# A fused graph block on one core: mix, edge table and last layer put in another order, a larger ring for indirect DMAs, and two token-expert units a turn

## The chip, the core and the metric
The kernel runs on one core of a Trainium2 chip. The metric is the device time of one execution in microseconds; the figure for the kernel before is the median of three runs. The engines are TensorE (PE in the rows; PEld its weight loads), VectorE (DVE), ScalarE (ACT), GpSimd (POOL) and SyncE (SP), which here only starts DMAs.

## What is computed
3125 nodes of 256 features, 50000 edges sorted by target.

```python
xn = layernorm(x)
x = x + gnn(xn, edges) + mix(xn)
x = x + moe(layernorm(x))

# gnn, three layers:
agg = segment_sum(h[src], dst)
z = (1 + eps) * h + agg
h = relu(layernorm(relu(z @ W1 + b1) @ W2 + b2 + h) * gamma + beta)

# mix: attention over the feature dimension (one 64x64 matrix a head),
# then a norm and an MLP 256 -> 768 -> 256 with gelu
x = x + xf;  h = gelu(norm(x) @ w_fc1 + b_fc1) @ w_fc2 + b_fc2;  return x + h

# moe: 8 experts, top 2 by a router, 256 -> 256 -> 256 with gelu
out = tokens + sum_e combine[:, e] * (gelu(tokens @ w1[e] + b1[e]) @ w2[e] + b2[e])
```

## The kernel before
Nodes and tokens are held in 25 tiles of 125 rows (`NT`, `P`). Everything lies in five areas of SBUF (`arena`, `rows_area`, `tokens`, `work`, `small`), from which named tiles are carved, and many share memory at different times. Each engine has its own written-out program, with semaphores between them. What sets the order of the work is a common list of **turns**: in turn n every engine does its part of what is due in turn n, always in the same sequence within a turn.

**Before the turns.** x is loaded and normalised; the attention is folded into one 256 x 256 matrix. Then comes the mix, as a software pipeline of `AHEAD` = 22 iterations: per iteration `mix_xf` of tile i (L731), `mix_hT` of i-2 (L741, a transpose), `mix_f1` of i-3 (L753, 12 matmuls of fc1, seen as 24 records), `mix_f2` of i-5 (L761, 6 matmuls of fc2, 12 records). VectorE does `mix_out`, `mix_norm`, `mix_pre` with its statistics, and `low`. Beside it VectorE counts the edges below each tile (`count_below`), `starts` makes from the counts the places where the tiles' edge windows begin (in the iteration after `T_WIN` = 13), SyncE then loads 25 windows of sources and 25 of targets (L520, L521), `convert` (L1231 and on) turns them into indices at the end of iteration 19 and `tables` makes doubled one-hot inputs of them at the end of iteration 21. The mix has 8 more steps, which run in turns 0 to 7.

**Table turns, 0 to 27.** The adjacency is made as a dense fp8 table of 25 x 25 blocks in `arena`: for source tile j, `rank` (L781, L783) finds each edge's rank, `permute` (L795) sorts, `places` (L1331) builds one-hots of 1024 columns in the tile `oh`, `count` (L808) multiplies them, ScalarE evicts (`evict`, L1793). Within a turn TensorE runs through g = 0 to 6 with `count(turn - 3, g)`, and at fixed g `rank`, `mix_f2` (g = 0), `mix_f1` (g = 2), `mix_hT` and `mix_xf` (g = 4), then the sums of layer 0 (`first_sums`, L827).

**Layers.** Layer 0's MLP of tile t is at turn t + 9. Layers 1 and 2 multiply the node rows (fp16 high and low part) with the whole table in 48 pieces (`PIECES`, `dense`, L851), one a turn from `AT[l]` on: a piece is a chunk of up to 4 target tiles, one half of the features and a quarter of the source tiles. Beside a turn's piece stand, by `SPREAD`, the MLP of a tile (`mlp1` L870 in its turn, `mlp2` L884 in the next), VectorE's `pre_ln`, `ln`, and in layer 2 the token's norm: `x2` (L1430) and `tok_n` (L1441) two turns after `mlp1`, `tok_T` (L912) three, the router's `tok_lg` (L923) four.

**Tokens.** The tiles form two groups (`TOKEN_GROUPS`). When a group's last tile has its logits, VectorE chooses the two experts (`choose`, L1451 to L1463), TensorE ranks the tokens by expert (`token_ranks`, L933 to L937), `place` makes the rows' new places. GpSimd scatters the token rows to DRAM by expert (`scatter`, L2049, two indirect DMAs a tile, two a turn), SyncE loads them in units of 128 rows of one expert, and per unit VectorE copies the expert's weights (`unit_w`, L1514), TensorE does `unit_T`, `unit_1`, `unit_2` (L948, L958, L969), 14 matmuls in all, VectorE adds the bias (`unit_y`, L1523), SyncE stores. There are 64 units, 35 of group 0 and 29 of group 1. Units are taken from turn `UNIT_AT` on, `UNITS_A_TURN` = 1 a turn, and all that are left in the last turn. After the second group's scatters GpSimd does 25 adds (`tok_acc`, L2055) and gathers the results back (`gather`, L2066, two a tile); VectorE combines them (L1541, L1542), group 0 beside group 1's units, group 1 at the end.

```python
AT = [0, NT + 6, NT + 6 + DENSE]           # DENSE = 48
FIRST = [[t + 9 for t in range(NT)]] + [[AT[l] + n for n in SPREAD] for l in (1, 2)]
UNIT_AT = AT[2] + DENSE + 2
UNITS_A_TURN = 1
TURNS = FIRST[2][NT - 1] + 7
```

Of the kernel before, what the change touches and what calls it, by code (L numbers as in the profile page):

```python
# [31 lines left out]
TOKEN_GROUPS = [14, 11]  # L32
# [7 lines left out]
def graph_block_kernel(nc, x, src, dst, gW1, gb1, gW2, gb2, geps, ggamma, gbeta,  # L40
# [11 lines left out]
    N, D = x.shape  # L52
# [34 lines left out]
    with ctx:  # L87
# [15 lines left out]
        HS = NT * D  # L103
# [56 lines left out]
        table = table8[:, 0:NT * NT * P].rearrange("p (j i d) -> p j i d", j=NT, i=NT)  # L160
# [9 lines left out]
        tTt = take(128, 3, KD, P)  # L170
# [4 lines left out]
        bebc = take(P, D)  # L175
        folded = carve(work, 3554)(P, 489, dt=i32)
# [26 lines left out]
        take = carve(arena, -(-EARLY * NT * P // 4), TABLE - 1)  # L203
# [49 lines left out]
        oh = take(128, 2, 8, 128, dt=fp16)  # L253
# [6 lines left out]
        wbase = take(128, NT * KW)  # L260
        wsf = take(128, NT * KW)
        wdf = take(128, NT * KW)
        wt1 = take(128, NT * KW)
        wt2 = take(128, NT * KW)
        valid = take(128, NT * KW)
        take = carve(arena, SCRATCH + 3 * NT * KW)
# [107 lines left out]
        PIECES += [[(c, f, a)] for c in range(2) for f in range(KD) for a in (2, 3)]  # L374
# [79 lines left out]
        T_WIN = 13  # L454
# [10 lines left out]
        def _(sp):  # L465
# [169 lines left out]
        def _(pe):  # L635
# [108 lines left out]
            def mix_f1(t):  # L744
                pe.wait_ge(m_hTs, t + 1)
                if t > AHEAD - 2:
                    pe.wait_ge(m_g, t)
                elif t >= 2:
                    pe.wait_ge(m_g, t - 1)
                for m in range(KF):  # L750
# [4 lines left out]

            def mix_f2(t):
                pe.wait_ge(m_g, t + 1)
                if t:
                    pe.wait_ge(m_out, t)
                for k in range(KF):  # L760
                    i = mm(bank[f2_bank(t)][0:P, 0:D], lhsT=gT[:, t % 2, k, :], rhs=fc2[:, k, :], start=(k == 0), stop=(k == KF - 1))  # L761
                i.then_inc(m_f2, 1)
# [49 lines left out]
            def first_sums(t, g):  # L812
# [12 lines left out]
                for i in range(g * NT // NG, (g + 1) * NT // NG):  # L825
                    for part in range(2):
                        ins = mm(bank[4 + f][:, 0:w * P], lhsT=HsA[:, i, part, f * 128:(f + 1) * 128],  # L827
                                 rhs=table[:, at:at + w, i, :],
# [1352 lines left out]
```

## Time and profile before

| | us |
|---|---|
| median of three runs | 1194.12 (1192.36 to 1194.68) |
| the profiled execution | 1191.61 |
| its span | 1189.7 |
| TensorE busy | 1014.9 (85%) |
| VectorE busy | 680.8 (57%) |
| GpSimd busy | 466.0 (39%) |
| ScalarE busy | 363.7 (31%) |
| mean granted TensorE clock | 0.937 of full |

Busy times are sums over the span; the stages have different limits, so they are read by stretch. A row of a timeline gives start and duration in microseconds, engine, line of the kernel, operation, what it writes and reads, how many instructions were merged, and in brackets how long the engine stood idle before it and what ended that. TensorE's clock has two levels, 1.2 and 2.4 GHz; "PEclk" gives the granted share of the higher one.

### The profile page before, as it was taken

The page shows a single profiled execution, that of the slowest core. Times are in us where ns is not written, and L with a number is a line of the kernel's source. Part 1 is how long each engine was busy: PE and PEld are TensorE (multiplying, and loading weights), DVE is VectorE, ACT ScalarE, POOL GpSimd, SP SyncE. Part 2 cuts the span into 40 slices and gives each one's busy share as a digit, 9 for nine tenths or more (in the row PEclk, how much of TensorE's full clock was granted, in tenths as well). Part 3 has the DMA queues.
Part 4 walks back from the last instruction along what each step waited for, and adds up shares of the span by engine and source line. Part 5 has one row for each costly group of instructions (what it writes and reads, how often), then busy time and mean ns, then how long its engine had stood idle before and what let it go on. Part 6 is the DMA issues. An engine that isn't in the chain of part 4 may idle for free.

```text
span 1189.7 us, 20585 instructions
## 1 busy us (share of the span) xinstructions
PE 1014.9 (85%) x7153; PEld 775.2 (65%) x7153; DVE 680.8 (57%) x1627; ACT 363.7 (31%) x1077; POOL 466.0 (39%) x649
## 2 busy tenths in 40 slices
PE   7999984769999999988999999999987858999830
PEld 5699873657888888854565567555555647888720
DVE  6555424577999999711575324156555454556632
ACT  3332230233455555622122222112121112444410
POOL 7266442210034434433242223133314653676635
PEclk9899996889999999999999999999998976999975
DMA  8300012000800000000400000300000242646634
GB/s 201 133 5 1 4 13 66 11 12 2 297 10 2 1 2 1 2 1 2 136 2 1 1 1 20 120 1 1 1 1 21 58 136 80 180 136 170 174 113 120
DMA packets 71706, 66.59 MB, mean 56 GB/s; under 512 B 26603, under 2 KB 67911, under 8 KB 71424
## 3 DMA queue, kind: packets, MB, share of 16 engines
q1 hardware_dynamic: 58800, 52.30, 14.8%
q0 software_dynamic: 12800, 12.92, 4.3%
q8 instruction: 61, 1.00, 0.3%
q14 instruction: 45, 0.37, 0.1%
HBM read 40.70 MB, written 32.78 MB: 62 GB/s over the span
## 4 chain that ended last, share of the span: by engine, by line
PE 57%; DVE 13%; POOL 10%; issue 9%; ACT 5%; SPq 3%; DMA 2%; POOLq 0%; DVEq 0%; ACTq 0%
PE bank L851 16%; PE bank L958 6%; PE bank L761 5%; PE bank L969 5%; PE bank L753 4%; PE bank L884 4%; PE bank L827 4%; PE bank L870 3%; DVE arena L1331 2%; PE bank L643 2%; POOL xs_rows L2049 2%; POOL arena L2066 1%; POOL work L2013 1%; DVE work L1368 1%; PE bank L731 1%
## 5 line engine op out<-in xcount | busy, mean ns | idle before, releaser
L827 PE MATMUL bank<-arena,HsA 125*128 125x250 fp8e4 (+1 forms) x1200 | 160.7, 275 | 0.0
L851 PE MATMUL bank<-arena,HsA 125*128 125x500 fp8e4 (+2 forms) x700 | 145.0, 359 | 0.0
L851 PE MATMUL bank<-arena,tokens 125*128 125x500 fp8e4 (+2 forms) x700 | 141.1, 352 | 0.0
L1931 POOL TENSOR_SCALAR small<-small 125x1 f32<-125x1 f32 x75 | 25.8, 345 | 282.3 <-DVE small L1374 181.0
L827 PEld LDWEIGHTS bank<-arena,HsA 125*128 125x128 f16 x1200 | 109.8, 97 | 15.3
L1793 ACT ACTIVATE arena<-bank 125x500 fp8e4<-125x500 f32 (+1 forms) x175 | 94.5, 551 | 81.1 <-PE bank L808 79.8
L1331 DVE TENSOR_TENSOR arena<-arena 128x1024 f16<-128x1024 f16 x150 | 108.0, 734 | 16.9 <-PE bank L808 16.9
L851 PEld LDWEIGHTS bank<-arena,HsA 125*128 125x128 f16 x700 | 69.0, 101 | 61.1 <-issue 2.9
L851 PEld LDWEIGHTS bank<-arena,tokens 125*128 125x128 f16 x700 | 67.3, 96 | 59.9 <-issue 0.4
L1368 DVE TENSOR_TENSOR work<-bank,rows_area 125x256 f32<-125x256 f32 x75 | 31.7, 423 | 126.1 <-PE bank L884 125.3
L1815 ACT ACTIVATE rows_area<-work 125x256 f32<-125x256 f32 x75 | 31.3, 417 | 198.5 <-DVE work L1384 157.1
L761 PE MATMUL bank<-arena 128*125 128x256 f32 x300 | 79.9, 421 | 11.6 <-DVE tokens L1227 11.6
L884 PE MATMUL bank<-work 128*125 128x256 f32 x300 | 79.6, 387 | 7.3 <-ACT work L1804 7.3
L2004 POOL TENSOR_TENSOR small<-small 125x1 f32<-125x1 f32 x50 | 28.3, 566 | 144.0 <-DVE small L1377 143.9
L958 PE MATMUL bank<-arena 128*128 128x128 f32 x512 | 73.1, 288 | 12.9 <-ACT arena L1844 6.9
L2066 POOL DMA_INDIRECT arena<-ys_rows,work x50 | 64.0, 1281 | 51.2 <-issue 32.0
L870 PE MATMUL bank<-zT,work 128*128 128x125 f32 x600 | 80.0, 277 | 0.0
L870 PEld LDWEIGHTS bank<-zT,work 128*128 128x128 f32 x600 | 76.8, 193 | 4.7
L808 PE MATMUL bank<-arena 128*128 128x125 f16 x625 | 62.7, 219 | 18.6 <-DVE arena L1331 14.0
L2049 POOL DMA_INDIRECT xs_rows<-tokens,work x50 | 65.1, 1303 | 33.8 <-issue 30.4
L761 PEld LDWEIGHTS bank<-arena 128*125 128x125 f32 x300 | 62.4, 211 | 23.4 <-issue 12.0
L958 PEld LDWEIGHTS bank<-arena 128*128 128x128 f32 x512 | 65.5, 200 | 18.6 <-ACT arena L1844 10.6
(259 smaller groups left out, 1848.2 us busy)
## 6 DMA issues: line engine op xcount, KB each, us to landing
arena<-xs_rows SPq DMA_DIRECT2D x64, 128.0 KB, 3.0
ys_rows<-arena SPq DMA_DIRECT2D x64, 128.0 KB, 2.9
xs_rows<-in_x SPq DMA_DIRECT2D x2, 3125.0 KB, 20.6
arena<-in_L_ffn_w SPq DMA_DIRECT2D x16, 256.0 KB, 3.7
h_rows<-rows_area SPq DMA_DIRECT2D x5, 625.0 KB
acc_rows<-tokens SPq DMA_DIRECT2D x5, 625.0 KB
tokens<-acc_rows SPq DMA_DIRECT2D x5, 625.0 KB
out_x<-rows_area SPq DMA_DIRECT2D x25, 125.0 KB
```

Source lines behind the costliest of these rows:

```text
L761: i = mm(bank[f2_bank(t)][0:P, 0:D], lhsT=gT[:, t % 2, k, :], rhs=fc2[:, k, :], start=(k == 0), stop=(k == KF - 1))
L808: i = mm(bank[2 + n % 2][:, tile_cols(ii)], lhsT=oh[:, n % 2, ii, :], rhs=oh[:, n % 2, 4 + ii, 0:P], start=True, stop=True)
L827: ins = mm(bank[4 + f][:, 0:w * P], lhsT=HsA[:, i, part, f * 128:(f + 1) * 128], rhs=table[:, at:at + w, i, :], start=(i == 0 and part == ...
L851: ins = mm(bank[b][:, 0:w * P], lhsT=hs_of(l)[:, i, part, f * 128:(f + 1) * 128], rhs=table[:, at:at + w, i, :], start=(i == 0 and part == ...
L870: i = mm(bank[6][:, tile_cols(m)], lhsT=W1[:, k, m * 128:(m + 1) * 128], rhs=zT[:, k, tile_cols(t)], start=(k == 0), stop=(k == KD - 1))
L884: i = mm(bank[7][0:P, 0:D], lhsT=tTs[:, n % 2, k, :], rhs=W2[:, k, :], start=(k == 0), stop=(k == KD - 1))
L958: i = mm(bank[1 + q % 2][:, m * 128:(m + 1) * 128], lhsT=wcur[:, q % 3, k * D + m * 128:k * D + (m + 1) * 128], rhs=xT[:, q % 2, k, :], st ...
L969: i = mm(bank[(3, 7)[q % 2]][:, 0:D], lhsT=gTe[:, q % 2, k, :], rhs=wcur[:, q % 3, (2 + k) * D:(3 + k) * D], start=(k == 0), stop=(k == KD ...
L1331: v.tensor_tensor(oh[:, n % 2, :, :].rearrange("p c (n w) -> p c n w", w=2), pairs(Vd[:, j % 2, 8 * g:8 * g + 8, :], 64), in_pairs(iota1, ...
L1793: a.activation(table[:, j, 4 * g:4 * g + w, :].rearrange("p i d -> p (i d)"), bank[2 + n % 2][0:P, 0:w * P], ACT.Copy, scale=0.125, satura ...
L2049: g.indirect_dma_start(out=xs_drams[n], out_offset=bass.IndirectOffsetOnAxis(ap=pos[:, k, t:t + 1], axis=0), in_=tok[:, t, :], in_offset=N ...
L2066: g.indirect_dma_start(out=yg[:, t % 4, k, :], out_offset=None, in_=ys_drams[n], in_offset=bass.IndirectOffsetOnAxis(ap=pos[:, k, t:t + 1] ...
```

## The change
- **Mix and windows.** Three counts an iteration from iteration 3 on, not two from 4; `T_WIN` 9, not 13; `convert` at the end of iteration 18, `tables` at the end of 20.
- **Turns 0 to 7.** `mix_f1` and `mix_f2` are cut in halves, which stand at g = 2, 3 and g = 0, 1; `rank` comes after the second half of `mix_f2`. `mix_xf` moves to g = 5, ScalarE's gelus follow half by half, VectorE's `mix_out` stands ahead of `ranks`.
- **Table.** The blocks of a source column j lie at slot (j - 4) mod 25; with that chunk 0 lies at the table's end. `oh` moves from `arena` to `work`, where it shares memory with `tTt`; `arena` gets smaller by 1130 words a partition, and three experts, not two, are loaded late: when layer 2's chunk 0 is done, not at layer 2's end. b2 and the unit areas wait for chunk 4.
- **Layers.** `AT` is 0, 28, 76 (0, 31, 79 before). The first two chunks take quarter 2 of all four (chunk, half) pairs and then quarter 3. `SPREAD` has tiles 0 to 5 and 8 to 11 in consecutive turns.
- **Tokens.** Groups of 13 and 12 tiles (33 and 31 units). `token_ranks` comes one turn after `choose`. Units from `AT[2]` + 49 on, two a turn; the first twelve stand in six turns, the rest in the last.
- **Ring.** `dynamic_dma_scratch_size` 8192, not 4096.

```diff
-TOKEN_GROUPS = [14, 11]
+TOKEN_GROUPS = [13, 12]
...
+        def table(j, n, i):
+            at = (j - CHUNKS[0]) % NT
+            return tables[:, at:at + n, i, :]
...
-        AT = [0, NT + 6, NT + 6 + DENSE]
+        AT = [0, NT + 3, NT + 3 + DENSE]
-        SPREAD = [8, 9, 11, 12, 14, 15, 17, 18, 20, 22, 24, 26, 28, 29, 31, 33, 36, 38, 40, 42, 44, 45, 46, 48, 49]
+        SPREAD = [10, 11, 12, 13, 14, 15, 17, 18, 20, 21, 22, 23, 28, 30, 32, 34, 36, 38, 40, 42, 44, 45, 46, 48, 49]
-        UNIT_AT = AT[2] + DENSE + 2
-        UNITS_A_TURN = 1
+        UNIT_AT = AT[2] + DENSE + 1
+        UNITS_A_TURN = 2
...
-        PIECES += [[(c, f, a)] for c in range(2) for f in range(KD) for a in (2, 3)]
+        PIECES += [[(c, f, a)] for a in (2, 3) for c in range(2) for f in range(KD)]
...
-        T_WIN = 13
+        T_WIN = 9
...
-            sp.wait_ge(d_mm, 2 * KD * NC)
+            sp.wait_ge(d_mm, KD * NC + KD)
             for e in range(X - LATE, X):
                 load_expert(e, e_late)
+            sp.wait_ge(d_mm, KD * NC + 5 * KD)
...
                 if q >= 2:
                     pe.wait_ge(u_y, q - 1)
-                else:
+                elif q == 1:
                     pe.wait_ge(l_pre, LWN)
...
-                    if g == 0 and turn < NT:
+                    if g < 2:
+                        mix(turn + AHEAD, (lambda t: half_f2(t, g), F2_LAG))
+                    if g == (1 if turn + AHEAD < MIX_TURNS else 0) and turn < NT:
                         rank(turn)
-                    if g == 0:
-                        mix(turn + AHEAD, (mix_f2, F2_LAG))
-                    if g == 2:
-                        mix(turn + AHEAD, (mix_f1, F1_LAG))
+                    if 2 <= g < 4:
+                        mix(turn + AHEAD, (lambda t: half_f1(t, g - 2), F1_LAG))
                     if g == 4:
-                        mix(turn + AHEAD, (mix_hT, HT_LAG), (mix_xf, 0))
+                        mix(turn + AHEAD, (mix_hT, HT_LAG))
+                    if g == 5:
+                        mix(turn + AHEAD, (mix_xf, 0))
...
+                for t in due(2, turn - 6):
+                    if group_end(t) is not None:
+                        token_ranks(group_end(t))
                 for t in due(2, turn - 3):
                     tok_T(t)
...
-                for t in due(2, turn - 5):
-                    if group_end(t) is not None:
-                        token_ranks(group_end(t))
...
-                if i >= 4:
-                    count_below(2)
-                if i == AHEAD - 3:
+                if i >= 3:
+                    count_below(3)
+                if i == AHEAD - 4:
                     convert()
-                if i == AHEAD - 1:
+                if i == AHEAD - 2:
                     tables()
...
-                    dve.wait_ge(d_mm, 2 * KD * NC)
-                if q == 1:
                     dve.wait_ge(e_late, 16 * 4 * LATE)
+                    dve.wait_ge(d_mm, KD * NC + 5 * KD)
...
-dynamic_dma_scratch_size=4096)
+dynamic_dma_scratch_size=8192)
```

TensorE's queue in turn 1, before: the rank (L781, L783), which waits for VectorE's `four_columns` (b_s4), stands ahead of fc2 (L761), fc1 (L753), the transpose (L741) and the xf product (L731).

```order
L781 MATMUL bank<-arena 128x476 [waits b_x,b_s4]
L783 MATMUL bank<-arena 128x448
L783 MATMUL bank<-arena 128x336
L783 MATMUL bank<-arena 128x224
L783 MATMUL bank<-arena 128x112
L761 MATMUL bank<-arena 125x256 [waits m_out,m_g]
L761 MATMUL bank<-arena 125x256 x5
L753 MATMUL bank<-arena 128x125 [waits m_g,m_hTs]
L753 MATMUL bank<-arena 128x125 x11
```

The same turn in the change (fc2 is L776, the rank L801 and L803, fc1 L763):

```order
L776 MATMUL bank<-arena 125x256 [waits m_out,m_g]
L776 MATMUL bank<-arena 125x256 x5
L801 MATMUL bank<-arena 128x476 [waits b_x,b_s4]
L803 MATMUL bank<-arena 128x448
L803 MATMUL bank<-arena 128x336
L803 MATMUL bank<-arena 128x224
L803 MATMUL bank<-arena 128x112
L763 MATMUL bank<-arena 128x125 [waits m_g,m_hTs]
L763 MATMUL bank<-arena 128x125 x11
```

The six matmuls of fc2 have moved ahead of the five of the rank; what they wait for is the same.

TensorE's queue where group 0's `token_ranks` stands (L933), before: behind the piece, the token transpose (L912) and `mlp2` (L884) of its own turn, and it waits for `choose` (r_M).

```order
L851 MATMUL bank<-arena,HsA 128x500 [waits l_lo]
L851 MATMUL bank<-arena,HsA 128x500 x11
L912 MATMUL bank<-ident,tokens 128x125 [waits t_lgs,t_Ts,t_t]
L912 MATMUL bank<-ident,tokens 128x125
L884 MATMUL bank<-work 125x256 [waits l_pre,l_re]
L884 MATMUL bank<-work 125x256
L933 MATMUL bank<-work 125x112 [waits r_M]
```

In the change (L871 the piece, L932 the transpose, L904 `mlp2`, L953 the ranks):

```order
L871 MATMUL bank<-arena,HsA 128x500 [waits l_lo]
L871 MATMUL bank<-arena,HsA 128x500 x11
L932 MATMUL bank<-ident,tokens 128x125 [waits t_lgs,t_Ts,t_t]
L932 MATMUL bank<-ident,tokens 128x125
L904 MATMUL bank<-work 125x256 [waits l_pre,l_re]
L904 MATMUL bank<-work 125x256
L871 MATMUL bank<-arena,HsA 128x500 [waits l_lo]
L871 MATMUL bank<-arena,HsA 128x500 x11
L953 MATMUL bank<-work 125x104 [waits r_M]
```

The next turn's piece now stands between `mlp2` and the ranks.

TensorE's queue at the first unit, before: `mlp2` of tile 24 (L884) and logits (L923) come ahead of unit 0's transpose (L948), which waits for its rows (u_ld0); the transpose of tile 23's tokens (L912) is behind it.

```order
L884 MATMUL bank<-work 125x256 [waits l_pre,l_re]
L884 MATMUL bank<-work 125x256
L923 MATMUL bank<-small,work 125x8 [waits t_lgs,t_Ts]
L923 MATMUL bank<-small,work 125x8
L948 MATMUL bank<-ident,arena 128x128 [waits a_add,u_ld0]
L948 MATMUL bank<-ident,arena 128x128
L912 MATMUL bank<-ident,tokens 128x125 [waits t_lgs,t_Ts,t_t]
```

In the change (L968 `unit_T`, L978 `unit_1`, L904 `mlp2`, L943 logits):

```order
L968 MATMUL bank<-ident,arena 128x128 [waits a_add,u_ld0]
L968 MATMUL bank<-ident,arena 128x128
L968 MATMUL bank<-ident,arena 128x128 [waits u_xT,u_ld1]
L968 MATMUL bank<-ident,arena 128x128
L978 MATMUL bank<-arena 128x128 [waits u_w,u_xT]
L978 MATMUL bank<-arena 128x128 x3
L904 MATMUL bank<-work 125x256 [waits l_pre,l_re]
L904 MATMUL bank<-work 125x256
```

Two units begin ahead of `mlp2` of tile 24, and ten more stand in the five turns up to the one in which VectorE chooses for group 1.

## Rows read from the trace of the kernel before

**Rows 1.** Stretches: us, busy of each engine (instructions), granted clock, DMA share, GB/s.
```profile
210.00:240.00 30.00, 20.42 (x146) 16.94 (x144) 16.79 (x37) 6.75 (x27) 8.24 (x14) 0.89 0.06 19
...
390.00:420.00 30.00, 29.07 (x314) 24.30 (x312) 28.75 (x60) 16.82 (x47) 13.21 (x18) 1.00 0.01 2
...
1050.00:1080.00 30.00, 28.95 (x198) 25.94 (x199) 17.67 (x30) 14.03 (x42) 16.51 (x20) 1.00 0.40 122
```

**Rows 2.** The chain that ended last, at the start of the window loads: start, duration, what.
```profile
139.95 0.47 SPq L519
```

**Rows 3.** Timeline of TensorE, mix and first table turns.
```profile
161.72 2.76 PE L761 MATMUL bank<-arena 128*125 128x256 f32 x12
...
168.08 2.76 PE L761 MATMUL bank<-arena 128*125 128x256 f32 x12
...
186.24 5.04 PE L761 MATMUL bank<-arena 128*125 128x256 f32 x12 [11.63 <-DVE tokens L1227]
...
194.01 1.03 PE L731 MATMUL bank<-arena,zT 128*125 128x256 f32 x4
202.46 0.58 PE L781 MATMUL bank<-arena 128*128 128x476 f16 x1 [7.42 <-DVE arena L1287]
...
203.77 4.81 PE L761 MATMUL bank<-arena 128*125 128x256 f32 x12
...
211.30 1.03 PE L731 MATMUL bank<-arena,zT 128*125 128x256 f32 x4
...
236.32 1.03 PE L731 MATMUL bank<-arena,zT 128*125 128x256 f32 x4
...
243.11 0.60 PE L808 MATMUL bank<-arena 128*128 128x125 f16 x4 [5.32 <-DVE arena L1331]
```

**Rows 4.** Timeline of VectorE in the same stretch.
```profile
181.26 0.38 DVE L1233 CAST arena<-arena 128x425 f32<-128x425 int32 x1 [11.56 <-DMA arena<-in_dst]
...
212.37 0.42 DVE L1211 TENSOR_TENSOR arena<-bank,arena 125x256 f32<-125x256 f32 x1 [3.33 <-PE bank L731]
...
215.87 0.39 DVE L1287 TENSOR_TENSOR arena<-arena 128x476 f16<-128x476 f16 x1
...
241.85 1.21 DVE L1331 TENSOR_TENSOR arena<-arena 128x1024 f16<-128x1024 f16 x1
```

**Rows 5.** The page's costliest groups: busy, mean ns of one | idle before, releaser.
```profile
L1331 DVE TENSOR_TENSOR arena<-arena 128x1024 f16<-128x1024 f16 x150 | 108.0, 734 | 16.9 <-PE bank L808 16.9
```

**Rows 6.** Timeline of TensorE, the tail of layer 0.
```profile
535.29 1.92 PE L884 MATMUL bank<-work 128*125 128x256 f32 x4 [4.21 <-ACT work L1804]
...
547.85 5.69 PE L851 MATMUL bank<-arena,tokens 125*128 125x500 fp8e4 x26
```

**Rows 7.** Timeline of TensorE, layer 2 and the first unit.
```profile
803.33 0.43 PE L912 MATMUL bank<-ident,tokens 125*128 125x125 f32 x2 [1.28 <-DVE tokens L1441]
...
896.29 0.35 PE L933 MATMUL bank<-work 125*125 125x112 f16 x1 [6.68 <-DVE work L1462]
...
937.21 0.43 PE L912 MATMUL bank<-ident,tokens 125*128 125x125 f32 x2 [4.03 <-DVE tokens L1441]
...
980.45 0.69 PE L948 MATMUL bank<-ident,arena 128*128 128x128 f32 x2 [9.39 <-DMA arena<-xs_rows]
```

**Rows 8.** Timeline of GpSimd: scatters (L2049) and gathers (L2066).
```profile
931.12 1.20 POOL L2049 DMA_INDIRECT xs_rows<-tokens,work  x1 [3.29 <-issue]
...
1041.54 1.69 POOL L2049 DMA_INDIRECT xs_rows<-tokens,work  x1 [0.30 <-issue]
...
1078.41 1.65 POOL L2066 DMA_INDIRECT arena<-ys_rows,work  x1 [13.49 <-DMA ys_rows<-arena]
...
1146.75 1.22 POOL L2066 DMA_INDIRECT arena<-ys_rows,work  x1 [18.89 <-issue]
...
1178.94 1.21 POOL L2066 DMA_INDIRECT arena<-ys_rows,work  x1 [0.31 <-issue]
```

**Rows 9.** Timeline of VectorE: the first instruction of choose for group 1.
```profile
992.76 0.23 DVE L1451 TENSOR_REDUCE zT<-work 125x11 f32<-125x88 f32 x1
```

More of the change, by code:

```diff
@@ L169, in graph_block_kernel @@
         tTs = take(128, 2, KD, P)
-        tTt = take(128, 3, KD, P)
         W1 = take(128, KD, D)
@@ L175, in graph_block_kernel @@
         bebc = take(P, D)
+        oh = carve(work, 2804)(128, 2, 8, 128, dt=fp16)
+        tTt = take(128, 3, KD, P)
         folded = carve(work, 3554)(P, 489, dt=i32)
@@ L202, in graph_block_kernel @@
         EARLY = 6
-        take = carve(arena, -(-EARLY * NT * P // 4), TABLE - 1)
+        take = carve(arena, -(-(EARLY - CHUNKS[0]) * NT * P // 4), (NT - CHUNKS[0]) * NT * P // 4)
         ones_row = take(1, 128)
@@ L259, in graph_block_kernel @@
         wdst = take(128, NT * KW, dt=i32)
-        wbase = take(128, NT * KW)
         wsf = take(128, NT * KW)
         wdf = take(128, NT * KW)
+        valid = take(128, NT * KW)
+        take = carve(work, 2804)
+        wbase = take(128, NT * KW)
         wt1 = take(128, NT * KW)
         wt2 = take(128, NT * KW)
-        valid = take(128, NT * KW)
-        take = carve(arena, SCRATCH + 3 * NT * KW)
+        take = carve(arena, SCRATCH + 2 * NT * KW)
         dst_all = take(P, ET, dt=i32)
@@ L742, in mix_hT, with half_f1 @@
                 i.then_inc(m_hT, 1)
[L744 to L750, printed above, removed]
+            def half_f1(t, half):
+                if half == 0:
+                    pe.wait_ge(m_hTs, t + 1)
+                    if t > AHEAD - 2:
+                        pe.wait_ge(m_g, t)
+                    elif t >= 2:
+                        pe.wait_ge(m_g, t - 1)
+                for m in ((0, 1, 2, 3) if half == 0 else range(4, KF)):
                     o = bank[f1_bank(t, m)][:, tile_cols(m % 4)]
@@ L754, in mix_f1, with half_f2 @@
                 i.then_inc(m_f1, 1)
-            def mix_f2(t):
[L757 to L762, printed above, removed]
+            def mix_f1(t):
+                half_f1(t, 0)
+                half_f1(t, 1)
+            def half_f2(t, half):
+                if half == 0:
+                    pe.wait_ge(m_g, t + 1)
+                    if t:
+                        pe.wait_ge(m_out, t)
+                for k in range(half * KF // 2, (half + 1) * KF // 2):
+                    i = mm(bank[f2_bank(t)][0:P, 0:D], lhsT=gT[:, t % 2, k, :], rhs=fc2[:, k, :], start=(k == 0), stop=(k == KF - 1))
+                if half:
+                    i.then_inc(m_f2, 1)
+            def mix_f2(t):
+                half_f2(t, 0)
+                half_f2(t, 1)
             def mix(i, *steps):
@@ L1580, in _ @@
                     places(t0, 2)
+                mix(turn + AHEAD, (mix_out, F2_LAG))
                 if 0 <= j - 1 < NT:
@@ L1586, in _ @@
                     places(t0, 4)
-                mix(turn + AHEAD, (mix_out, F2_LAG))
                 for t in due(0, turn - 1):
```

37 lines of the change are left out of this document (18 added, 19 removed).

## The prediction

> **What bounds the kernel now.** I read the busy time by stretch first, then the chain of work that ended last, then each engine's timeline where TensorE stands still. By stretch [rows 1] there are three kinds of place. The table turns (390 to 420 us) have VectorE busy 28.75 of 30 us: it bounds them. The token-expert units (1050 to 1080) have TensorE busy 28.95 of 30 at the full clock, 198 matmul records for 14 a unit, so 14.1 units, 2.12 us each: TensorE bounds them. And at 210 to 240 nobody is the bound: TensorE 20.4, VectorE 16.8 of 30, granted clock 0.89. Such stretches, where engines wait for each other in turn, are what a new order can win. They lie in four places: the end of the mix and the first turns (174 to 280), the tail of layer 0 (527 to 572), the tail of layer 2 (889 to 980) and the last exchange of tokens (1141 to the end). Work that is moved inside a stretch with a busy bound is worth nothing.
>
> **1. The edge windows, earlier.** The chain shows SyncE starting the 50 window loads at 140 us [rows 2]; VectorE's convert waits 11.56 us for the last of them and starts at 181.26 [rows 4], TensorE stands 11.63 us behind it, and its next six fc2 matmuls then take 5.04 us, not 2.76 [rows 3], because the granted clock has fallen to the 1.2 GHz level. The change starts the loads four mix iterations earlier. An iteration is 6.36 us (161.72 to 168.08) [rows 3], so they end near 181.3 - 25.4 = 155.9, and the convert, one iteration earlier, starts near 163. The wait is gone: 11.63 + 2.28 = 13.9. The convert's own 4.4 us (181.26 to 185.6) delay mix_out by some 3 us, which TensorE's 6.36 us loop covers but for an estimated 0.6. **Saved 13.3** (bounds 11 and 14). The third count per iteration fits into VectorE's idle time there.
>
> **2. Turns 0 to 7.** Turn 0 runs from the end of the xf product at 195.04 to the next at 212.33, 17.3 us, with 7.42 us idle behind the tables and fc2 at 4.81 us [rows 3]. The tables now come an iteration earlier, and the fc2 product stands ahead of the rank. TensorE's work is an iteration without its gaps, 6.36, plus the rank, 1.3 (202.46 to 203.77). I take 7.8: saved 9.5. Turns 1 and 2 last 25.0 us together (212.33 to 237.35). In each, the rank waited for VectorE's chain from the mix statistics to four_columns, 212.37 to 216.27, 3.9 us [rows 4]; now 2.7 us of fc2 stand in front of it, 1.3 us of gap are left, and the clock need not fall. Turn 1 becomes 8.6 and turn 2, with the permutation, 8.6: saved 7.8. Turn 3 keeps its 5.32 us wait for the first one-hot build [rows 3], because count(0, 0) stands ahead of everything moved; the interleaving saves some 2 there, and 2 in turns 4 to 7 together. **Saved 21.3.** Above: 25, if turn 3 also loses its low clock. Below: 14. There, by the nearest row, GpSimd's work beside it stretches VectorE's builds: one takes 1.21 us [rows 4] against a mean of 0.734 [rows 5]. The three two-input operations in the chain, 0.5 us more each, in three turns give back 4.5, and the next queue behind them about 3. The Trainium skill, SBUF — State Buffer, section Who interferes with whom, has the harsher form: a VectorE operation with two SBUF inputs and a GpSimd one that reads SBUF exclude each other for a whole instruction. By that rule the sum would go to the lower bound of this part; by the row it stays near the value taken.
>
> From turn 8 on VectorE's instructions and order are the same and it is the bound: 0.
>
> **3. Layer 1 starts three turns earlier.** In layer 0's tail a tile's chain is 7.3 us a turn (idle of 4.21 us before the second-layer product); with a double piece of layer 1 (5.69 us) beside it [rows 6], it is 9.3. Before: turn 30 bare, 31 to 34 with double pieces. Now turns 28 and 29 get 5.5 us more each on a busy TensorE, 30 and 31 have doubles, 32 to 34 singles of 2.55 and so 7.3 us. By turn 35 that is 7 us later with 7.65 us more of layer 1 done: even. A clock that doesn't fall gives 1. **Saved 1** (-3 to 3).
>
> **4. Tiles closer together.** Layer 2's tiles 0 to 5 and 8 to 11 come in consecutive turns, not two in three or one in two. Where a turn holds both mlp2 of one tile and the token norm of the one before, TensorE waits 1.28 us for it [rows 7]; four such waits become some nine, of 0.6 to 1.3. **Lost 2** with layer 1's share (0 to 6 lost).
>
> **5. First exchange.** token_ranks(0) waited 6.68 us for choose, which VectorE does in the same turn [rows 7]. It now stands a turn later, behind a 2.55 us piece: **saved 2.6** (0 to 5). The scatters: after every nine GpSimd is stuck, 3.29 us before the one at 931 [rows 8] and twice more in 28, as if nine filled the ring and the tenth waited till all had landed. The first holds tok_rs, tok_n and TensorE, 4.03 us and low-clock pieces behind it [rows 7]. With twice the ring 26 scatters should stall once, not three times. **Saved 4.5** (0 to 7).
>
> **6. Units beside the tail.** Unit 0 waited 9.39 us for the last scatter's landing and its load [rows 7]; now the scatters end two turns before it. But choose(1), the next thing the end hangs on, starts 26 us after mlp1(24) now (966.97 to 992.76) [rows 9]. In the new order it follows four turns with two units and VectorE's work of tiles 23 and 24, 8.3, 6, 4.3 and 4.3 us: about 0.8 later. In exchange 8 units are done by then, not 3: 5 x 2.12 = 10.6. The second exchange then meets a shorter group: 24 scatters, then 20 us of tok_acc, as before, and gathers that began at 1078.41 [rows 8]. They now begin near the same distance behind choose less the ring stalls, while unit 38, whose turn holds the first combine, comes some 5 us before its rows land: VectorE stops, TensorE with it, 5. Last, the end needs 24 gathers, not 22, at (1178.94 - 1146.75) / 21 = 1.53 [rows 8]: 3. **Saved 2** (-5 to 9).
>
> Sum: 13.3 + 21.3 + 1 - 2 + 2.6 + 4.5 + 2 = 42.7. The profiled execution took 1191.6, so 1148.9; the median of the runs stands 2.5 above it. **Forecast 1151.5 us**, written 1152. About 0.2% is what a measurement of this kernel can tell from no change.
>
> **Rivals.**
> (a) *VectorE takes over turns 0 to 7.* For it: 16.79 us of VectorE in the 30 us from 210 to 240 [rows 1], in which 2.2 turns pass, are 7.6 us a turn, 1 us under the 8.6 that I forecast, and the 1.21 us build shows what GpSimd can add. Against: VectorE's instructions behind the chain wait for nothing in the new order, and part of the 16.79 is such stretching already. Half of part 2 goes: 1162.
> (b) *The second exchange comes late.* Beside two units a turn GpSimd generates its scatters slower. The slowest takes 1.69 us [rows 8] against 1.2; 24 at that rate are 12 us more, and group 1's first unit, which has only some 3 us in hand, waits them out: 1164. The Trainium skill, SBUF — State Buffer, section SBUF: two separate sides, has a rule by which this would come: VectorE's fp32 copies (one of 1026 columns a unit) lock descriptor generation out. The trace shows most scatters beside such copies at 1.2.
> (c) *Slower.* The one-hot buffer moves from `arena` into `work`. If there each build takes 1.21 us in every turn, as one did, 150 of them cost 150 x 0.48 = 72 us on the engine that bounds the turns: 1223. It decides from 42.7 / 150 = 0.28 us a build. Against it: nothing in the trace ties a build's time to its place; the 1.21 has a GpSimd operation beside it.
> (d) *The change does nothing,* because what is won in front waits at layer 0's tail or at the exchanges. But TensorE or VectorE is busy 95% or more between, so a shift in front should arrive at the end. 1194.
>
> **How the numbers follow.** Forecast 0.66 with its own range 1142 to 1160 (some parts at their bounds, not all); (a) 0.16, (b) 0.12, (c) 0.04, (d) 0.02. Range 1140 to 1168: the forecast's, (a) and (b) with their spread. Faster by over 0.2%: 0.94; within: 0.02; slower: 0.04.
>
> **What would show it.** Right: no DMA wait of convert; TensorE idle under 1 us before turn 0, 1 to 2 us in turns 1 and 2, about 5 once in turn 3; dense pieces of layer 1 beside the last first-layer sums; GpSimd stuck once in the first 26 scatters; two units in each of six turns with tile work; and a wait of about 5 us at the first combine. Wrong: a table turn longer than 10.7 us, TensorE waiting for group 1's first rows, or a GpSimd stall still every nine scatters.

## The result, and the profile after

| | before | after |
|---|---|---|
| median of 20 runs each, us | 1195.3 | 1185.4 (1174.2 to 1192.6) |
| ratio of the comparison | | 0.9883, 95% interval 0.9846 to 0.992 |
| profiled execution, its span | 1191.6, 1189.7 | 1189.85, 1188.0 |
| TensorE busy, VectorE busy | 1014.9, 680.8 | 1014.8, 693.5 |

The change is faster by 1.2% by this ratio (by 0.8% if the two medians are divided), not by the forecast 3.6%, and lies outside the range. The ratio leaves out single runs over 1.5% above the fastest of their kernel. Its times form two groups of ten: 1174.2 to 1182.7 and 1188.0 to 1192.6. The profile fell into the upper one; no run of the lower one was profiled. The kernel before has two groups as well (7 of its 20 runs at 1205 to 1214, against 1192 to 1197 for the rest), so the 0.2% that the prediction gave as the limit of a measurement was far too small. That is the first thing to explain; the second is why even the lower group (median 1179.4) is 28 us above the forecast.

First the front, where the forecast looked for most of the gain. TensorE's timeline after the change, to hold against [rows 3] (L776 is fc2, L740 the xf product, L801 the rank, L828 the count):

```profile
177.32 1.03 PE L740 MATMUL bank<-arena,zT 128*125 128x256 f32 x4
178.18 2.76 PE L776 MATMUL bank<-arena 128*125 128x256 f32 x12
...
184.69 2.84 PE L776 MATMUL bank<-arena 128*125 128x256 f32 x12
187.86 0.38 PE L801 MATMUL bank<-arena 128*128 128x476 f16 x1 [0.33 <-DVE arena L1310]
...
197.00 0.38 PE L801 MATMUL bank<-arena 128*128 128x476 f16 x1 [1.87 <-DVE arena L1310]
...
205.67 0.38 PE L801 MATMUL bank<-arena 128*128 128x476 f16 x1 [0.59 <-DVE arena L1310]
...
209.31 1.03 PE L740 MATMUL bank<-arena,zT 128*125 128x256 f32 x4
...
216.10 0.60 PE L828 MATMUL bank<-work 128*128 128x125 f16 x4 [5.32 <-DVE work L1354]
```

The wait of 11.63 us is gone, the rank waits 0.33, 1.87 and 0.59 us where it waited 7.42, 3.99 and 3.14, and the clock stays up in turns 0 to 2. The wait of 5.32 us for the first one-hot build stands, and the clock falls behind it as before. This part went nearly as foreseen.

Then the places that the forecast did not see. TensorE's gaps from layer 0's tail to the units (L904 is `mlp2`, L916 the transpose of h, L1040 a transpose in the check of the table, L953 the token ranks, L978 `unit_1`):

```profile
541.87 2.04 PE L904 MATMUL bank<-work 128*125 128x256 f32 x4 [2.56 <-ACT work L1826]
...
558.99 0.65 PE L916 MATMUL bank<-ident,rows_area 125*128 125x125 f32 x2 [3.07 <-ACT zT L1846]
...
638.57 0.37 PE L1040 MATMUL bank<-ident,small 128*1 128x128 f32 x1 [5.82 <-DVE small L1432]
...
878.91 0.26 PE L953 MATMUL bank<-work 125*125 125x104 f16 x1 [4.04 <-DVE work L1486]
...
1052.08 2.05 PE L978 MATMUL bank<-arena 128*128 128x128 f32 x8 [14.98 <-issue]
```

The last is the largest gap of the whole program. `unit_1` needs the expert's weights, which VectorE copies (L1537). VectorE and GpSimd there:

```profile
1035.18 0.42 DVE L1546 TENSOR_TENSOR arena<-bank,arena 128x256 f32<-128x256 f32 x1 [0.83 <-PE bank L989]
1036.23 15.75 DVE L1537 COPY arena<-arena 128x1026 f32 x1 [0.63 <-issue]
1051.89 0.41 DVE L1546 TENSOR_TENSOR arena<-bank,arena 128x256 f32<-128x256 f32 x1
```

```profile
925.32 1.34 POOL L2071 DMA_INDIRECT xs_rows<-tokens,work  x1 [0.21 <-issue]
929.92 1.20 POOL L2071 DMA_INDIRECT xs_rows<-tokens,work  x1 [3.27 <-issue]
...
1027.47 1.70 POOL L2071 DMA_INDIRECT xs_rows<-tokens,work  x1 [4.16 <-issue]
...
1035.42 16.00 POOL L2077 TENSOR_TENSOR rows_area<-rows_area,tokens 125x256 f32<-125x256 f32 x25
1067.99 1.53 POOL L2088 DMA_INDIRECT arena<-ys_rows,work  x1 [16.58 <-DMA ys_rows<-arena]
...
1142.50 1.21 POOL L2088 DMA_INDIRECT arena<-ys_rows,work  x1 [21.44 <-issue]
...
1177.77 1.21 POOL L2088 DMA_INDIRECT arena<-ys_rows,work  x1 [0.30 <-issue]
```

One copy, 0.70 us in the median, takes 15.75 us. It starts 0.8 us into GpSimd's row of 25 adds (`tok_acc`) and ends 0.6 us behind it. In the profile before the change, a run of that kernel's lower group, the same row took longer, and the copies got through:

```profile
1044.76 20.16 POOL L2055 TENSOR_TENSOR rows_area<-rows_area,tokens 125x256 f32<-125x256 f32 x25
```

```profile
1045.92 1.12 DVE L1514 COPY arena<-arena 128x1026 f32 x1 [0.37 <-issue]
...
1059.43 1.91 DVE L1514 COPY arena<-arena 128x1026 f32 x1 [0.47 <-issue]
```

So either the copies get in between the adds (20.16 us for the row, longest copy 1.91) or one is held throughout (16.00, 15.75). The GpSimd rows also show the ring: it now holds after nineteen scatters, once a group, where it held after nine [rows 8].

The profiles differ by 1.7 us; the one after is of an upper group, the one before of a lower. By stretch, between the same instructions in both, in us won:

| | forecast | measured |
|---|---|---|
| load and norm, to the first xf product | 0 | -4.0 |
| mix, to xf of tile 21 (part 1) | 13.3 | 14.3 |
| turns 0 to 7 (part 2) | 21.3 | 17.7 |
| turns 8 to 24 | 0 | -2.7 |
| layer 0's tail and layer 1 (part 3; all of part 4 is in the next row) | 1 | -11.3 |
| layer 2, to `mlp1` of tile 24 (parts 4, 5) | 5.1 | 4.4 |
| from there to the last unit's end (part 6 without its last term) | 5 | -14.1 |
| last unit to the end | -3 | -2.6 |

### The profile page after: what moved, and what is told of

Same layout as the page of the kernel before. It is cut to its first block, busy times and chain, and to the rows that moved or that the text cites. A ratio compares the mean times of both kernels' runs of the same rounds, so it can differ in the third digit from the quotient of the medians.

```text
span 1188.0 us, 20586 instructions
## 1 busy us (share of the span) xinstructions
PE 1014.8 (85%) x7153; PEld 774.6 (65%) x7153; DVE 693.5 (58%) x1627; ACT 364.3 (31%) x1077; POOL 471.1 (40%) x649
## 4 chain that ended last, share of the span: by engine, by line
PE 56%; DVE 15%; POOL 13%; issue 9%; ACT 5%; DMA 2%; DVEq 0%; SPq 0%; POOLq 0%; ACTq 0%
PE bank L871 17%; PE bank L978 6%; PE bank L763 5%; PE bank L989 5%; PE bank L776 5%; PE bank L904 4%; PE bank L847 3%; PE bank L890 3%; POOL small L1954 2%; DVE work L1354 2%; POOL xs_rows L2071 2%; POOL arena L2088 2%; POOL work L2035 2%; PE bank L740 2%; DVE work L1391 2%
## 5 line engine op out<-in xcount | busy, mean ns | idle before, releaser
L871 PE MATMUL bank<-arena,tokens 125*128 125x500 fp8e4 (+2 forms) x700 | 146.5, 362 | 0.0
L871 PE MATMUL bank<-arena,HsA 125*128 125x500 fp8e4 (+2 forms) x700 | 142.3, 354 | 0.0
L847 PEld LDWEIGHTS bank<-arena,HsA 125*128 125x128 f16 x1200 | 109.6, 97 | 15.2
L871 PEld LDWEIGHTS bank<-arena,tokens 125*128 125x128 f16 x700 | 68.9, 99 | 63.9 <-issue 7.1
L1354 DVE TENSOR_TENSOR work<-arena 128x1024 f16<-128x1024 f16 x150 | 107.4, 732 | 3.8 <-PE bank L828 3.4
L871 PEld LDWEIGHTS bank<-arena,HsA 125*128 125x128 f16 x700 | 68.1, 99 | 60.5 <-issue 2.1
L978 PE MATMUL bank<-arena 128*128 128x128 f32 x512 | 74.4, 291 | 32.8 <-issue 22.3
L978 PEld LDWEIGHTS bank<-arena 128*128 128x128 f32 x512 | 66.8, 203 | 38.5 <-issue 26.0
L1826 ACT ACTIVATE work<-bank,small 128x125 f32<-128x125 f32 x150 | 46.2, 360 | 126.4 <-PE bank L890 126.2
L904 PE MATMUL bank<-work 128*125 128x256 f32 x300 | 79.4, 387 | 5.4 <-ACT work L1826 5.4
L828 PE MATMUL bank<-work 128*128 128x125 f16 x625 | 64.0, 220 | 23.1 <-DVE work L1354 17.6
L1537 DVE COPY arena<-arena 128x1026 f32 x64 | 63.1, 986 | 26.6 <-issue 18.2
```

The lines of the kernel that those rows point to most:

```text
L828: i = mm(bank[2 + n % 2][:, tile_cols(ii)], lhsT=oh[:, n % 2, ii, :], rhs=oh[:, n % 2, 4 + ii, 0:P], start=True, stop=True)
L871: ins = mm(bank[b][:, 0:w * P], lhsT=hs_of(l)[:, i, part, f * 128:(f + 1) * 128], rhs=table(at, w, i), start=(i == 0 and part == 0), stop= ...
L904: i = mm(bank[7][0:P, 0:D], lhsT=tTs[:, n % 2, k, :], rhs=W2[:, k, :], start=(k == 0), stop=(k == KD - 1))
L978: i = mm(bank[1 + q % 2][:, m * 128:(m + 1) * 128], lhsT=wcur[:, q % 3, k * D + m * 128:k * D + (m + 1) * 128], rhs=xT[:, q % 2, k, :], st ...
L1354: v.tensor_tensor(oh[:, n % 2, :, :].rearrange("p c (n w) -> p c n w", w=2), pairs(Vd[:, j % 2, 8 * g:8 * g + 8, :], 64), in_pairs(iota1, ...
L1537: v.tensor_copy(wcur[:, q % 3, :], wall[:, bass.ds(slot[q], 1), :].rearrange("p a w -> p (a w)")).then_inc(u_w, 1)
```

## The experiments

A time is the median of 5, 6 or 12 runs. Kernels that were timed in different sessions are compared by their medians, and where it matters by their ratios to the kernel before, which ran in each session.

**The held copy.** Are the two groups of times the copy? The adds are spread between the gathers, in the change and in the kernel before.

```diff
-            for t in range(NT):
+            for t in range(3):
                 tok_acc(t)
             for t in range(NT):
                 gather(t)
+                if t + 3 < NT:
+                    tok_acc(t + 3)
```

> The changed kernel, with GpSimd's 25 adds of the token rows no longer in one row ahead of the gathers: three come first, then one behind each tile's two gathers. Theory 1 (the row of 25 adds can hold VectorE's 1026-column weight copy for its whole length: 15.75 us in the profile, 14.98 us of TensorE idle): no long copy, no TensorE gap over 3 us among the units, one group of times at 1172 to 1179, median 1175. Theory 2 (the times 1174 to 1180 and 1188 to 1191 of the changed kernel have another cause, as the clock at the start): two groups stay, median between 1180 and 1188.

> The kernel before with the same edit of the adds. Theory 1: its profile had no held copy, so the lower group of its times stays (1192 to 1195, or some us less, since the gathers of the first group start earlier), and the upper group (1205 to 1214, 7 of 20 runs) is gone. Theory 2: both groups stay.

Measured: 1181.0 (1179.0 to 1181.9, 6 runs) and 1202.2 (1200.5 to 1204.2, 12 runs), ratios 0.9853 (0.981 to 0.9896) and 1.005 (1.0026 to 1.0074). One group each: none of 18 runs lies where the upper groups were, at 1188 to 1193 and at 1205 to 1214. But in both the median is above the lower group, 6 us above the 1175 expected in the change and 7 above the 1192 to 1195 expected before. The profile of the first shows one reason:

```profile
1129.94 1.21 POOL L2088 DMA_INDIRECT arena<-ys_rows,work  x1 [0.30 <-issue]
1131.17 0.73 POOL L2077 TENSOR_TENSOR rows_area<-rows_area,tokens 125x256 f32<-125x256 f32 x1
1132.09 1.23 POOL L2088 DMA_INDIRECT arena<-ys_rows,work  x1 [0.18 <-issue]
```

An add between two of the last gathers, on the path to the end, each time. So two adds go behind each tile of the first group instead:

```diff
-                if t + 3 < NT:
-                    tok_acc(t + 3)
+                for a in range(2 * t + 3, min(2 * t + 5, NT)):
+                    tok_acc(a)
```

> The changed kernel with the 25 adds spread over the gathers of the first group alone (three ahead, then two behind each tile's gathers), so that none stands between the last 24 gathers. In the run with one add behind each tile the first gather of group 1 came 14.1 us earlier, but the last gather only 8.5 us earlier: 12 adds between them took the rest. Theory 1 (held copy is all of the upper group of times): median 1175, one group, 1172 to 1178. Rival (the spread adds cost something of their own beside the units): 1178 to 1181.

Measured: 1175.0 (1171.2 to 1179.8), the median as theory 1 has it, three of six runs outside its range, and no copy is held. It is also 4 us under the lower group's median of 1179.4, so part of this gain is not the held copy. The view of the copy's line, with the shortest, median and longest in ns:

```profile
L1537 DVE COPY arena<-arena x64: 680/698/1260, 955.5 to 1118.1; 128x1026 f32 x64
```

**One unit a turn, ring of 4096.** Both on the first of these kernels.

```diff
-        UNITS_A_TURN = 2
+        UNITS_A_TURN = 1
```

> The changed kernel with the adds spread, and one unit a turn, not two, beside the last tiles. Theory of the prediction (two a turn gain five units of 2.12 us but delay the second exchange): by then 6 units, not 12, are done, choose for group 1 starts 5 us earlier than with two, and the end is 2 to 6 us later than that of the kernel with the adds spread alone. Rival (the second exchange bounds the end, so units in front are worth nothing and the delay of choose costs): 3 to 6 us earlier.

```diff
-dynamic_dma_scratch_size=8192)
+dynamic_dma_scratch_size=4096)
```

> The changed kernel with the adds spread, and the ring for indirect DMAs at 4096 bytes as before. Theory (nine scatters fill that ring, nineteen the larger one): GpSimd stands 2 to 4 us after every nine scatters, twice more in each group than with 8192; 4 to 8 us slower than with the adds spread alone. Rival (the stalls of the first group lie beside TensorE's own work and only those of the second reach the end): 2 to 4 us slower.

Measured: 1175.7 and 1187.6, against 1181.0. One unit a turn is 5.2 us faster: the theory of the prediction falls. The smaller ring is 6.6 us slower and holds GpSimd after every nine: 3.29 and 2.64 us in the first group, 4.50 and 4.94 in the second, one hold more in each group than with 8192. TensorE then waits 4.18 us for the rows of a unit of group 1 (at 1046.72 us), which it does not with 8192. On the kernel with the better placed adds:

> The same and one unit a turn instead of two. Choose for group 1 came 13 us earlier with one unit than with two, and the end 5 us earlier. Theory (VectorE, which works in order, waits for unit products in each of these turns, so that choose is late, and the second exchange then bounds the end): 1169 to 1171, 5 us under the run with two units. Rival (with the adds out of the way the end is bound by the sum of TensorE's unit work, which is less done at choose with one unit): no difference to two units.

Measured: 1168.2 (1167.0 to 1170.8), 6.8 under two units. TensorE from `mlp1` of tile 24 to choose for group 1: from and to, length in us, busy (instructions), granted clock, DMA share, GB/s. With two units (the change), then with one:

```profile
948.47:979.90 31.43, 26.10 (x165) 0.90 0.30 91
```

```profile
948.98:967.28 18.30, 14.86 (x94) 0.89 0.28 87
```

TensorE's queue takes the units in order with tile 24's last steps, so choose comes 31.4 us after `mlp1`, not 18.3. The units done by then are no profit: TensorE does the same 64 in either order.

**Layers from turn 31, from turn 30.** `AT = [0, NT + 6, ...]` and `[0, NT + 5, ...]` for `NT + 3`.

> On the kernel with one unit a turn and the adds spread: layers 1 and 2 begin three turns later, as before the change (AT 31, not 28). The profile of the change gave back some 6 us between the last table turn and layer 1, with gaps of 2.56 and 3.07 us and the clock at 1.2 GHz behind them. Theory 1 (the pieces were moved from the turns that need a filler to turns that need none): 3 to 6 us faster than with 28. Theory of the prediction (moving them is even): within 2 us.

> The same with AT 30: the four double pieces then stand beside turns 30 to 33, and no turn with a tile's chain is bare. Theory 1: 2 us faster than AT 31, since there one turn is bare (14 us for it and the next, against 9.3 each with a double piece), so 5 to 8 us faster than AT 28. Theory of the prediction: within 2 us of AT 28.

Measured: 1167.95 and 1167.1 against 1168.2. The start of the layers is even within the spread of the runs, as the prediction had it; my later theory falls.

**The front, undone in two parts.** `T_WIN` 13, `convert` at the end of iteration 19, `tables` of 21; and `rank(turn)` ahead of `half_f2`.

> On the kernel with one unit a turn and the adds spread (1168.2): the window loads, convert and the tables at their old times (T_WIN 13, convert at the end of iteration 19, tables at the end of 21). Theory of the prediction (what is won in front arrives at the end, term 1 is 13.3 us): 12 to 14 us slower, 1181. Rival (part of what is won in front is given back behind the tables, by the clock and by waits): 5 to 9 us slower.

> On the same kernel: TensorE's rank stands ahead of both halves of fc2 again in turns 0 to 7, all else as changed. Theory (the rank's wait for VectorE's chain was the cost of turns 0 to 2): TensorE waits 3 to 4 us in each of turns 0 to 2 again with the clock falling behind it, 8 to 14 us slower. Rival (VectorE's order, with the chain of the next tile earlier, did most of it): under 5 us slower.

Measured: 1190.0 and 1184.7, so 21.8 and 16.5 us slower, more than any expectation (the start run below, timed beside them, took 1168.4). TensorE's gaps, windows late and then rank first:

```profile
190.39 5.19 PE L776 MATMUL bank<-arena 128*125 128x256 f32 x12 [13.71 <-DVE tokens L1250]
...
206.67 0.58 PE L801 MATMUL bank<-arena 128*128 128x476 f16 x1 [4.73 <-DVE arena L1310]
```

```profile
186.54 0.38 PE L801 MATMUL bank<-arena 128*128 128x476 f16 x1 [3.15 <-DVE arena L1310]
...
198.29 0.38 PE L801 MATMUL bank<-arena 128*128 128x476 f16 x1 [4.47 <-DVE arena L1310]
...
211.22 0.38 PE L801 MATMUL bank<-arena 128*128 128x476 f16 x1 [3.28 <-DVE arena L1310]
```

In the first, the count of turn 0 is 22.7 us later than in the kernel without the undoing and the last gather 21.9; in the second, layer 0's `mlp1` of turn 25 is 15.2 us later and the last gather 14.2. So what is lost in front arrives at the end. The two together cost 38 us, more than the 32 that parts 1 and 2 won together, so neither number is the share of its part alone.

**The start.** The block that waits for the load of the targets moves behind the copies of the Gram matrix.

> On the same kernel: VectorE's three operations that wait for the load of the targets (L1153 to L1155) stand behind the copies of the Gram matrix, not ahead. In the changed kernel's profile this load came 1.2 us later than before, TensorE stood 1.2 us and then ran its next 9 us at the 1.2 GHz level, and the mix began at 55.4, not 51.5 us. Theory (that gap costs the 4 us): the mix begins at 50 to 51.5 us and the time falls by 2 to 4 us. Rival (the shift is given back later, as with the ring of 4096, where 3.8 us at the start were 0.9 us after the table turns): under 1.5 us.

Measured: 1168.4, no gain. The gap is gone, and still the mix begins at 54.2, since the granted clock falls there all the same, with TensorE busy (columns as above):

```profile
38.00:54.24 16.24, 15.89 (x68) 0.58 0.37 132
```

A mean of 0.58 over 16.24 us is 13.6 us at the lower level. The 24 narrow matmuls of L708 in this kernel, and in the one with the gap whose mix began at 52.6:

```profile
41.59 5.28 PE L708 MATMUL bank<-arena 128*128 128x1 f32 x24
```

```profile
41.92 2.84 PE L708 MATMUL bank<-arena 128*128 128x1 f32 x24
```

**The check of the table.** `judge()` and TensorE's transpose for it, L1040, at `AT[1] + 26`, not 24.

> On the same kernel: VectorE's check of the table and TensorE's transpose that waits for it (5.82 us idle in the profile of the change, 1.99 before) stand two turns later, in a turn of layer 1 without a tile. Theory (VectorE comes to the check 3.8 us later than TensorE since the tiles at 20 to 23 now follow each other): the wait is under 1 us and the time falls by 4 to 6 us. Rival (VectorE is behind there all the same and the wait shows up elsewhere): under 2 us.

> On the kernel with one unit a turn and the adds spread (1168.2, wait of 5.82 us at the check of the table): tiles 9 to 15 of layers 1 and 2 at 22, 24, 26, 28, 29, 31, 33 as before the change, the check in its old turn. Moving the check by two turns gave 7.0 us. Theory (the closer tiles put VectorE behind at the check: before, the wait was 1.99 us): the wait falls to about 2 us and the time by 3 to 5 us. Rival (the check was late by the earlier start of the layers): the wait stays at 5 to 6 us and the time within 2 us.

Measured: 1161.2 and 1163.5 against 1168.2. Layer 1 without the check in the way, and with it (from the first `mlp1` to the last; columns as above):

```profile
571.55:728.65 157.10, 153.45 (x900) 1.00 0.03 10
```

```profile
571.25:735.05 163.80, 155.12 (x901) 0.98 0.03 9
```

5.0 us less idle, and 1.7 less busy, since the clock stays up. By the ratios to the kernel before (0.9783 and 0.9737) the gain is 5.5 us, not 7.0. In the kernel before, the same transpose (L1014) waited 1.99 us, and with the old distances of the tiles the wait is 1.91 us again:

```profile
651.86 0.27 PE L1014 MATMUL bank<-ident,small 128*1 128x128 f32 x1 [1.99 <-DVE small L1408]
```

```profile
631.20 0.27 PE L1040 MATMUL bank<-ident,small 128*1 128x128 f32 x1 [1.91 <-DVE small L1432]
```

So the closer tiles put VectorE behind at the check. In the changed kernel itself, adds in one row and two units a turn:

> The changed kernel itself, two units a turn and the adds in one row, with the check of the table two turns later. Theory (a shift in front arrives at the end): each of the two groups of times 5 to 7 us earlier, 1168 to 1174 and 1181 to 1185. Rival (what is won ahead of the exchanges is waited out there): under 3 us.

Measured: 1183.4, five of six runs at 1182.0 to 1185.8 and one at 1170.9. The upper group's median went from 1190.1 to 1183.5, as expected; of the lower there is one run. Its profile, of the upper group, is the second with a held copy, again from 0.9 us into the adds (begun at 1031.85) to their end, with 14.99 us of TensorE idle behind it:

```profile
1032.72 15.69 DVE L1537 COPY arena<-arena 128x1026 f32 x1 [0.69 <-issue]
```

**The groups.** `TOKEN_GROUPS` [14, 11], the same with AT 30, and [12, 13], each against 1161.2.

> On the kernel with the check two turns later (1161.2): groups of 14 and 11 tiles, as before. Theory of the prediction (the last stretch is 24 gathers at 1.53 us, and 22 with 11 tiles): 3 us faster, less what the first exchange loses by starting a tile later, 0 to 3 us: 1158 to 1161. Rival (TensorE's units bound the end, and unit 0 comes late again): 1161 to 1165.

> The same with layers 1 and 2 starting at turns 30 and 78, not 28 and 76. From the run with AT 30 (1167.1 against 1168.2): within 2 us of the run with groups of 14 and 11.

> The kernel with the check two turns later (1161.2) and groups of 12 and 13 tiles. Groups of 14 and 11 were 11.7 us slower than 13 and 12, since unit 0 waited 8.43 us for its rows. Theory (with 13 the rows are in time, so an earlier first exchange wins nothing, and the end has two more gathers at 1.53 us): 2 to 5 us slower. Rival (more of the wait goes): 1 to 4 us faster.

Measured: 1172.9, 1169.8 and 1165.8. With 14 tiles unit 0 waits again:

```profile
952.64 0.69 PE L968 MATMUL bank<-ident,arena 128*128 128x128 f32 x2 [8.43 <-DMA arena<-xs_rows]
```

The groups of 13 and 12, which the prediction booked as a loss of 3 us, are worth 9 to 12 us against 14 and 11 (10 by the ratios, 0.9821 against 0.9737; with AT 30, 8, 0.9796 against the 0.9727 of the kernel below). They cost some 5 us behind the last unit (53.1 us against 48.2 in the profiles), as booked, and win more in front of it. Groups of 12 and 13 are 4.6 us slower, as the theory had it.

**The best of it.**

> The changed kernel with what has paid so far: one unit a turn, the adds spread over the first group's gathers, the check two turns later (1161.2 together), and layers 1 and 2 starting at turns 30 and 78. Theory (the start of the layers is even, 1.1 us in one comparison): 1158 to 1162. Rival (the four double pieces beside turns 30 to 33 save the 3.8 us that they seemed to in the profiles): 1156 to 1158.

Measured: 1160.5 (1156.8 to 1164.9), ratio to the kernel before 0.9727 (0.9701 to 0.9752): inside the first range. Against 1161.2 it is no difference that these runs can tell.

## Why the prediction was wrong

The rows of the table fall 41 us short of the forecast: 18.7 in part 6, 12.3 in part 3, 4.0 in the load and norm, 3.6 in part 2 and 2.7 in turns 8 to 24; the other rows nearly cancel. So two steps failed: part 6, with the copy that it did not see, and part 3 with part 4.

**Parts 1 and 2 were right.** They gave 14.3 and 17.7 us, forecast 13.3 and 21.3 (14 to 25). Turns 0 to 2 gave 16.7 of 17.3. Missing is the saving in turns 3 to 7: 1.0, not 4. The interleaved halves removed little, since TensorE waits there for VectorE's builds (5.32, 1.34, 1.33 and 1.00 us). The runs that undo each part show that a shift in front arrives at the end, so rival (d) is out. So is (a): turns 1 and 2 took 9.15 and 8.66 us, forecast 8.6 each.

**"From turn 8 on ... 0" was wrong by 2.7.** The order on VectorE is the same, but its phase against GpSimd's is not. A steady turn before took 10.66 us, now 10.84, over the 10.7 that the prediction named as a sign of being wrong. The two lines that grew, before and after:

```profile
404.18 0.46 DVE L1312 TENSOR_TENSOR arena<-arena 128x476 f16<-128x476 f16 x1
404.56 0.84 DVE L1314 TENSOR_TENSOR arena<-arena 128x476 f16<-128x476 f16 x1
```

```profile
377.37 0.55 DVE L1335 TENSOR_TENSOR arena<-arena 128x476 f16<-128x476 f16 x1
377.84 0.92 DVE L1337 TENSOR_TENSOR arena<-arena 128x476 f16<-128x476 f16 x1
```

They stand beside GpSimd's normalisation; 0.17 us a turn, 16 turns. That the shift against GpSimd is the cause is argued from these rows alone; nothing was tried on it. The one-hot builds of rival (c) take 732 ns in their new place, 734 before: it fell.

**Parts 3 and 4 are one step that failed: 1 us won became 11.3 lost, ahead of layer 2.** The prediction followed pieces and tiles and read no further: the 1.99 us at the check of the table was not among its rows. The check stands in a turn right behind four close tiles now, and moving it gives 6.7 us in the profiles and 7.0 in the times. The wait of before was worth some 2 of these, as the run with the old distances shows (layer 1 in 159.3 us there, against 163.8 and 157.1); the close tiles added 4.5. That is most of what layer 1 lost. The rest lies ahead of it. From `mlp1` of turn 25 to the first `mlp1` of layer 1, before and after (TensorE, columns as above):

```profile
487.59:585.12 97.53, 86.92 (x561) 0.98 0.12 35
```

```profile
462.21:571.11 108.90, 95.36 (x586) 0.95 0.12 31
```

That is 11.4 us longer, of which 5.1 are two pieces that the new `SPREAD` has ahead of this `mlp1` and not behind it. The other 6.3 are 2.9 us more idle (gaps of 2.56 and 3.07 us in place of one of 4.21) and the low clock behind the gaps. With the layers from turn 31 this stretch still takes 106.71 us, so some 4 of the 6.3 do not come from the early start; their cause is open. That the turns from which the layers start are even held, 1.1 us at most in the times.

**Part 5 held.** The ranks wait 4.04 us, 2.6 less than 6.68, just as forecast. GpSimd is held once in 26 scatters. The ring gives 6.6 us over both groups; the forecast had 4.5 (0 to 7) for the first alone.

**Part 6 is the other step that failed: 2 us won became 16.7 lost.** Most of it is the held copy. The prediction asked what GpSimd's operations do to VectorE's one-hot builds, and for the scatters, but left tok_acc at "20 us, as before", which put its effect on VectorE's copies at nothing. A held copy costs 15 us of TensorE's time where it occurs, in about half of the runs; the medians of the two groups are 10.7 us apart. Both profiles of the upper group show it, and with the adds moved no profile does, and the 12 runs of the two kernels that differ in nothing else have no upper group. The Trainium skill, SBUF — State Buffer, section Who interferes with whom, says that a VectorE copy in a two-port mode and a GpSimd instruction exclude each other, the second waiting until the first has finished. By that rule a copy would wait for one add, 0.64 us here (16.00 / 25); the rows show a wait through 24 adds. That the upper group of the kernel before has the same cause is likely, not shown: with the adds spread none of 12 runs is in it, against 5 of 23 of that kernel in the same session, but no profile caught it in the act.

The rest of part 6 came out near its sum by luck. From `mlp1` of tile 24 to the last unit's end: before, the change, and the change with the adds beside the first group's gathers (columns as above):

```profile
966.97:1140.95 173.98, 148.71 (x951) 0.92 0.49 140
```

```profile
948.47:1136.60 188.13, 151.42 (x953) 0.89 0.43 123
```

```profile
951.52:1121.92 170.40, 145.53 (x953) 0.96 0.48 136
```

Without the held copy this stretch is 3.6 us shorter than before (forecast 5) and what follows is 3.6 longer (forecast 3): 0 in all, forecast 2. But the terms were others. The prediction counted the eight units that are done at choose as 10.6 us of gain and their delay of choose as 0.8. The delay is 5.6 against the kernel before (25.79 us then, 31.43 now), and the units are no gain in themselves, for TensorE's total is fixed; only its idle time and its low clock count. Two units a turn cost 5.2 and 6.8 us in two comparisons. What did pay is that unit 0 no longer waits 9.39 us. The prediction saw this wait go, but the run with 14 and 11 tiles shows that the group size does it, and that was booked as a loss alone.

Of the other signs named: the forecast wait of 5 us at the first combine did not come (TensorE's largest gap there is 1.31 us), nor did rival (b)'s, for group 1's first rows.

With the held copy away, one unit a turn, and the check moved, the new order takes 1161.2, a ratio of 0.9737 (0.9684 to 0.979) to the kernel before: 31 us, where the prediction had 42.7. The reasons in front were right; in the change itself 30 of the 32 us that they won were lost elsewhere.

## What to carry to other kernels

Work that is only brought forward on an engine with a fixed total gains nothing by itself. Ask what it stands ahead of in the queue, and count idle time and low clock. When steps are packed closer, look for every rare step among them (a check, a reduction) that waits for the engine that is now behind. And when the times of a kernel form two groups, compare a profile with the longest duration of each line: a maximum twenty times the median names the culprit.

## What the runs showed of the hardware

- A long row of two-input adds on GpSimd can hold one fp32 copy on VectorE for its whole length (15.75 and 15.69 us, beginning 0.8 and 0.9 us into the row), or alternate with the copies (20.16 us for the row, 1.91 for the longest copy). With the row broken up by gathers the longest copy was 1.1 to 2.2 us in 17 profiles. What decides between the two was not found.
- In all profiles the granted clock falls to the 1.2 GHz level once between 35 and 60 us, for 7 to 14 us (6.8 before, 13.6 after), also with TensorE busy 15.89 of 16.24 us and no gap. Where it falls and how long it stays differs from run to run of the same code: the mix begins at 51.7 to 55.6 us in the profiles that share the change's code up to there, at 51.5 and 52.1 in two of the kernel before. So most of the 4.0 us of the table's first line need not be the change.
- The ring of 4096 bytes holds after nine indirect scatters of 125 rows, that of 8192 after nineteen.
